# Cross-attention with image prompts: a new order of the pieces in a shared PSUM bank, and a Gram copy moved to GpSimd

**Trace summary.** The page is one execution under the profiler, slowest core; times in us unless marked ns, Lnnn a source line. Parts: engine busy times, 40 slices in busy tenths (PEclk is TensorE's granted clock), DMA queues, the critical chain, the costliest instruction groups (busy, mean ns, idle before and its releaser), DMA issues. The chain is left out here.

```text
span 1047.0 us, 24861 instructions
## 1 busy us (share of the span) xinstructions
PE 908.6 (87%) x6698; PEld 856.2 (82%) x6698; DVE 869.2 (83%) x4166; ACT 752.8 (72%) x2633; POOL 612.8 (59%) x553
## 2 busy tenths in 40 slices
PE   5588888889988888998888899888889988888995
PEld 4478888888888888888888888888888888888883
DVE  4668888888888888888888888888888888888883
ACT  3377777777777777777777777777778777777760
POOL 3436756656565665656566566666656666665351
PEclk9789999999999999999999999999999999999996
DMA  6434444434344443434444334454434444433310
GB/s 221 113 101 121 110 132 117 117 105 111 98 122 133 118 115 105 111 98 122 131 120 115 103 100 110 122 130 117 115 101 113 104 121 130 119 91 77 82 57 25
DMA packets 71258, 116.50 MB, mean 111 GB/s; under 512 B 15360, under 2 KB 45520, under 8 KB 71120
## 3 DMA queue, kind: packets, MB, share of 16 engines
q1 hardware_dynamic: 70592, 114.75, 41.0%
q10 hardware_dynamic: 528, 0.17, 0.1%
HBM read 41.79 MB, written 10.81 MB: 50 GB/s over the span
## 5 line engine op out<-in xcount | busy, mean ns | idle before, releaser
L663 ACT ACTIVATE prob<-scoresP,nm 128x116 f32<-128x116 f32 x1280 | 358.5, 381 | 0.0
L527 PE MATMUL yP<-rhs,probT 116*128 116x138 f32 x2560 | 354.1, 280 | 0.1
L527 PEld LDWEIGHTS yP<-rhs,probT 116*128 116x128 f32 x2560 | 324.4, 190 | 1.7 <-issue 0.5
L839 DVE SCALAR_TENSOR_TENSOR yp<-yP,prob 128x116 f32<-128x116 f32 x1280 | 277.5, 272 | 39.6 <-PE yP L527 39.1
L1104 POOL TENSOR_TENSOR rnorm<-norm2c,expo 128x24 f32<-128x24 f32 x64 | 226.1, 3533 | 93.7 <-DVE norm2c L891 91.8
L679 ACT ACTIVATE probT<-stP 116x512 f32<-116x512 f32 x320 | 196.8, 615 | 63.6 <-PE stP L513 63.6
L806 DVE TENSOR_REDUCE nm<-scoresP 128x4 f32<-128x464 f32 x320 | 203.1, 635 | 41.4 <-PE scoresP L488 37.2
L513 PE MATMUL stP<-qs,ks 100*116 100x256 f32 x640 | 141.3, 302 | 15.1 <-ACT nmT L672 9.5
L488 PE MATMUL scoresP<-ks,qs 96*128 96x240 f32 x640 | 136.1, 294 | 6.4 <-ACT prob L663 4.6
L660 ACT COPY sip<-scoresP 128x16 f32<-128x16 f32 x320 | 58.6, 183 | 111.9 <-DVE nm L806 111.8
L401 PE MATMUL sharedP<-xhi,Wqhi 128*128 128x256 f32 x288 | 87.3, 308 | 46.4 <-DVE y_both L957 36.7
(11 more groups left out here) (132 smaller groups left out, 1930.6 us busy)
## 6 DMA issues: line engine op xcount, KB each, us to landing
xT<-in_xt SPq DMA_DIRECT2D x32, 384.0 KB, 3.3
qs<-qhi SPq DMA_DIRECT2D x128, 96.0 KB, 2.1
ks<-kdhi SPq DMA_DIRECT2D x128, 90.0 KB, 2.1
xn_both<-in_x SPq DMA_DIRECT2D x32, 320.0 KB, 4.2
out_y<-y_both SPq DMA_DIRECT2D x32, 320.0 KB, 2.3
qs<-qhi SPq DMA_DIRECT2D x128, 64.0 KB, 2.4
cT<-in_ctxt SPq DMA_DIRECT2D x32, 240.0 KB, 3.3
ks<-kdhi SPq DMA_DIRECT2D x128, 60.0 KB, 2.0
```

The source lines that it names most:

```text
L527: last = mm(yP[u % 2][:, q, h * YW:(h + 1) * YW], probT[:, u % 2, h, q * P:(q + 1) * P], rhs[b % 2][:, PAIR_AT[u], h * ZW:h * ZW + YW], st ...
L663: last = nc.scalar.activation(prob[:, u, k, :], sc[:, k, 0:T], ACT.Exp, bias=nm[:, u // HALF, k // 2, k % 2, u % HALF:u % HALF + 1])
L839: last = v.scalar_tensor_tensor(yp[:, 2 * q + h, :], yP[u % 2][:, q, at:at + T], 1.0, prob[:, u, 2 * q + h, :], ALU.mult, ALU.mult, accum_ ...
```

**Timings so far.**

- median of three runs: 1049.06 us
- the profiled execution: 1048.83 us, its span 1047.0 us
- TensorE busy (weight loads): 908.6 us, 87% (856.2 us, 82%)
- VectorE busy: 869.2 us, 83%
- ScalarE busy: 752.8 us, 72%
- GpSimd busy: 612.8 us, 59%
- mean granted TensorE clock: 0.976 of full

**Reference program.**

```python
q, k_t, v_t = heads(x @ W_q), heads(text @ W_k), heads(text @ W_v)
probs_t = softmax(q @ k_t.T * Dh**-0.5)
text_out = probs_t @ v_t
k_ip, v_ip = heads(ip @ W_k_ip), heads(ip @ W_v_ip)
sem = l2norm(probs_t @ text) @ l2norm(ip).T
probs_ip = softmax(q @ k_ip.T * Dh**-0.5 + 0.5 * sem) * spatial_mask
out = (text_out + probs_ip @ v_ip) @ W_out + b_out + x
```

**Patch.**

- `PIECES`: Q (`Q01`) now stands third, behind transposed K; the second projection half (`OUT1`) fourth, behind Q.
- ScalarE copies transposed K ahead of the unit's exponential; the high part of x and the copy of the last two output tiles (`TILES01`) come behind it.
- VectorE's operations of the image-prompt softmax and of the output are moved ahead of `y_times_p` or ahead of `evac_zlo` in their unit.
- A table of normalised prompt columns is made once (`ip_table`), and its columns are put into the V piece's operands; the products in `sharedP` are then already normalised. ScalarE copies them to `rhs`, and GpSimd repeats the first block nine times (`g_blocks`), where VectorE had copied and multiplied.
- Masked prompt keys are spread per batch by two GpSimd operations in place of six copies from a table.
- GpSimd's K blocks wait for the softmax of the image prompts of the same pass (`pip_done`).

```diff
-PIECES = [(K_ROWS, 1), (K_TRANSPOSED, 1), (OUT1, -3), (Q01, 2), (PIP, -2), (TILE2, -2), (TILES01, -2),
+PIECES = [(K_ROWS, 1), (K_TRANSPOSED, 1), (Q01, 2), (OUT1, -3), (PIP, -2), (TILE2, -2), (TILES01, -2),
           (VG, 1), (OUT0, -2), (Q2, 2)]
...
                 elif piece == VG:
                     wait(act, y_mm, UNITS * (b - 1))
-                    wait(act, g_spread, b)
                     copy(rhs[par][:, 0, ZW:YW], sharedP[0:T, 0:T])
-                    copy(ip_products[:], sharedP[0:T, T:T_ALL])
+                    both = rhs[par][:].rearrange("p j x -> p (j x)")[:, 0:2 * YW].rearrange("p (r x) -> p r x", r=2)
+                    copy(both[:, :, 0:N_IP], sharedP[0:T, T:T_ALL].unsqueeze(1).broadcast_to([T, 2, N_IP]))
...
-            BEFORE_EXP = (PIP, TILE2, TILES01)
+            BEFORE_EXP = (K_TRANSPOSED, PIP, TILE2)
...
                     if piece in BEFORE_EXP:
                         bank_piece(piece, b + off)
-                    if s == 0:
-                        split_x(b + 2)
                     exp_unit(*unit(b, s + 1))
...
                     if piece not in BEFORE_EXP:
                         bank_piece(piece, b + off)
+                    if s == 0:
+                        split_x(b + 2)
                     exp_transposed(*unit(b, s - 6))
...
-            def g_blocks(b):
-                par = b % 2
-                dve.wait_ge(*free_of(VG, b))
-                v.tensor_copy(rhs[par][:, 1:, ZW:YW], rhs[par][:, 0:1, ZW:YW].broadcast_to(
-                    [T, PAIRS - 1, T]))
-                for r in range(2):
-                    at = r * YW
-                    last = v.tensor_tensor(
-                        rhs[par][:, :, at:at + N_IP],
-                        ip_products[:].unsqueeze(1).broadcast_to([T, PAIRS, N_IP]),
-                        ipinv[0:T, b * N_IP:(b + 1) * N_IP].unsqueeze(1).broadcast_to([T, PAIRS, N_IP]),
-                        ALU.mult)
-                last.then_inc(g_spread, 1)
+            def ip_table():
+                dve.wait_ge(ip_inv, 1)
+                v.tensor_tensor(ipT, ipT, ipinv.broadcast_to([P, KE, B * N_IP]), ALU.mult).then_inc(ip_tables, 1)
+                dve.wait_ge(ip_tables, 1)
+                v.tensor_copy(ipnhi[:], ipT).then_inc(ip_tables, 1)
+                dve.wait_ge(ip_tables, 2)
+                v.tensor_tensor(ipnlo[:], ipT, ipnhi[:].bitcast(f32), ALU.subtract).then_inc(ip_tables, 1)
...
-                v.tensor_tensor(fscale[:].rearrange("p (q h) -> p q h", q=QB),
-                                frec[:].rearrange("p (q h) -> p q h", q=QB),
-                                smask[:].unsqueeze(2).broadcast_to([P, QB, H]), ALU.mult).then_inc(fscale_done, 1)
-                dve.wait_ge(fscale_done, b + 1)
                 if b >= 2:
                     dve.wait_ge(*mm_of(PIP, b - 2))
-                v.tensor_tensor(pip[b % 2][:].rearrange("p q (h n) -> p (q h) n", n=N_IP), fexp[:],
-                                per_head(fscale), ALU.mult).then_inc(pip_done, 1)
+                for q in range(QB):
+                    heads = slice(q * H, (q + 1) * H)
+                    last = v.scalar_tensor_tensor(pip[b % 2][:, q].rearrange("p (h n) -> p h n", n=N_IP),
+                                                  fexp[:, heads], smask[:, q:q + 1],
+                                                  frec[:, heads].unsqueeze(2).broadcast_to([P, H, N_IP]),
+                                                  ALU.mult, ALU.mult)
+                last.then_inc(pip_done, 1)
...
                     row_max(*unit(b, s + 1))
+                    if s == 2:
+                        ip_probs(b - 2)
                     if s in (3, 8):
                         max_high(b, s // HALF)
+                    if s == 4:
+                        low_pip(b - 2)
                     y_times_p(*unit(b, s - 8))
                     if s in (3, 8):
                         max_low(b, s // HALF)
+                    if s == 3:
+                        output(b - 3, 1)
+                    if s == 5:
+                        low_output(b - 2, TILE2)
+                    if s == 6:
+                        low_output(b - 2, TILES01)
+                    if s == 8:
+                        output(b - 2, 0)
                     evac_zlo(*unit(b, s - 8))
...
-                    if s == 2:
-                        ip_probs(b - 2)
-                        output(b - 3, 1)
...
+            def ip_context(b):
+                if b == 0:
+                    pool.wait_ge(ip_tables, 3)
+                cols = slice(b * N_IP, (b + 1) * N_IP)
+                g.tensor_copy(cvhi[:, :, T:T_ALL], ipnhi[:, :, cols].bitcast(f32))
+                g.tensor_copy(cvlo[:, :, T:T_ALL], ipnlo[:, :, cols].bitcast(f32))
                 pool.wait_ge(context_low, b + 1)
-                g.tensor_tensor(cvlo[:, :, 0:T_ALL], clo[:].bitcast(f32),
-                                twice_text[:].unsqueeze(1).broadcast_to([P, KE, T_ALL]), ALU.mult
+                g.tensor_tensor(cvlo[:, :, 0:T], clo[:].bitcast(f32), clo[:].bitcast(f32), ALU.add
                                 ).then_inc(context_twice, 1)
+
+            def g_blocks(b):
+                pool.wait_ge(*free_of(VG, b))
+                for at, n in ((ZW, T + N_IP), (0, N_IP)):
+                    last = g.tensor_copy(rhs[b % 2][:, 1:, at:at + n],
+                                         rhs[b % 2][:, 0:1, at:at + n].broadcast_to([T, PAIRS - 1, n]))
+                last.then_inc(g_spread, 1)
...
             def k_blocks(b):
                 pool.wait_ge(*free_of(K_TRANSPOSED, b))
+                wait(pool, pip_done, b - 2)
...
-                for m in range(KC):
-                    g.tensor_copy(kdhi[:, m, :, T:T_ALL], kdiphi[:, m, :, cols].bitcast(f32))
-                    last = g.tensor_copy(kdlo[:, m, :, T:T_ALL], kdiplo[:, m, :, cols].bitcast(f32))
-                last.then_inc(kd_ready, 1)
+                spread(kdhi[:, :, :, T:T_ALL], kiphi[:, :, cols].bitcast(f32), N_IP)
+                spread(kdlo[:, :, :, T:T_ALL], kiplo[:, :, cols].bitcast(f32), N_IP).then_inc(kd_ready, 1)
...
                 low_q(b + 1, Q2)
+                if b > -1:
+                    g_blocks(b)
                 divide(b - 2)
                 k_blocks(b + 1)
                 if b == -1:
                     ip_root()
+                    ip_context(0)
...
                 split_context(b + 2)
+                ip_context(b + 2)
```

More of the change, by code:

```diff
@@ L92, in cross_attention @@
         cvhi, cvlo = sb("cvhi", [P, KE, T_ALL + C], f32r), sb("cvlo", [P, KE, T_ALL + C], f32r)
-        chi, clo = cvhi[:, :, 0:T_ALL], sb("clo", [P, KE, T_ALL], f32r)
-        twice_text = sb("twice_text", [P, T_ALL])
+        chi, clo = cvhi[:, :, 0:T_ALL], sb("clo", [P, KE, T], f32r)
         ident, ones = sb("ident", [P, P]), sb("ones", [P, P])
@@ L99, in cross_attention @@
         expo = sb("expo", [P, 1])
-        ipinv = sb("ipinv", [P, B * N_IP])
         ipnorm = sb("ipnorm", [P, 1])
-        kdiphi = sb("kdiphi", [P, KC, 2, B * N_IP], f32r)
-        kdiplo = sb("kdiplo", [P, KC, 2, B * N_IP], f32r)
-        vip = sb("vip", [B * N_IP, 2, C], f32r)
+        kiphi = sb("kiphi", [P, KC, B * N_IP], f32r)
+        kiplo = sb("kiplo", [P, KC, B * N_IP], f32r)
+        ipnhi = sb("ipnhi", [P, KE, B * N_IP], f32r)
+        ipnlo = sb("ipnlo", [P, KE, B * N_IP], f32r)
         xT = [sb(f"xT{i}", [P, KC, S]) for i in range(2)]
@@ L118, in cross_attention @@
         k_rows = klo[0:T].rearrange("p m t -> p (m t)").bitcast(f32)[:, 0:C]
-        ip_products = sb("ip_products", [T, N_IP])
         kdhi, kdlo = sb("kdhi", [P, KC, 2, T_ALL], f32r), sb("kdlo", [P, KC, 2, T_ALL], f32r)
@@ L143, in cross_attention @@
         fused = sb("fused", [P, QB * H, N_IP])
-        fmax, fsum, frec, fscale = (sb(n, [P, QB * H]) for n in ("fmax", "fsum", "frec", "fscale"))
+        fmax, fsum, frec = (sb(n, [P, QB * H]) for n in ("fmax", "fsum", "frec"))
         fsh = sb("fsh", [P, QB * H, N_IP])
@@ L164, in cross_attention @@
         kipT = early(yp, KC, B * N_IP)
-        kiphi, kiplo = (early(prob, KC, B * N_IP, 3 * KE * C + KC * B * N_IP * i).bitcast(f32r) for i in range(2))
+        ipinv = early(prob, 1, B * N_IP, 3 * KE * C)
         Wq, Wvi, Wo = early(y_both, KC, CP), early(on_both, KE, C), early(xn_both, KC + 1, C)
+        vip = early(on_both, 2, C).bitcast(f32r)
         scoresP = [ps(f"scoresP{i}", [P, 512]) for i in range(2)]
@@ L193, in cross_attention @@
         ip_norm_mm, ip_k_mm, ip_v_mm = sem("ip_norm_mm"), sem("ip_k_mm"), sem("ip_v_mm")
-        kip_split, kdip_ready = sem("kip_split"), sem("kdip_ready")
+        kip_split = sem("kip_split")
         ip_floor, ip_inv, kip_ready, vip_ready = (sem("ip_floor"), sem("ip_inv"), sem("kip_ready"),
@@ L205, in cross_attention @@
                                                  sem("vbd_ready"))
-        q_low, g_spread = sem("q_low"), sem("g_spread")
```

(69 more changed lines are left out.)

**After the run.** The edit cost 0.89% of the run time.

The changed kernel takes 1058.00 us (median of five runs, 1056.72 to 1061.73) against 1049.39 us for the kernel before (five runs). The ratio is 1.0089, 95% interval 1.0063 to 1.0114: it is slower by 0.9%. The profiled execution took 1058.44 us, its span 1056.6 us.

What follows compares the result with a forecast made beforehand. The prediction took TensorE as the limit in the steady passes: 2.62 - 0.5 = 2.1 us, times 32 passes is 68 us; 1049 - 68 + 2 = 983, put at 980 us for smaller waits, range 955 to 1010.

Steps and rivals of the forecast that it cites:

- The waits that should go: TensorE's stands at two shared-bank pieces, 1.36 us (second-half add) and 1.26 us (transposed K copies) per pass, would be relieved.
- The step that failed: Steady passes: of 2.62 us of TensorE waits, 0.5 us is given back, leaving 2.1 us gained per pass.
- The term for x: Q comes one unit earlier and needs VectorE's low half of x: 0.5 us per pass allowed for it.
- freed VectorE time would give earlier row maxima: Steady passes: the 3.9 us taken off VectorE count only through earlier row maxima, as VectorE is not TensorE's average limit.
- VectorE's relief: Per pass VectorE loses 2.9 us of Gram copy and multiplies, and about 1 us of softmax multiply and scale step.
- the strongest way to a slower kernel: GpSimd's long copy locks out VectorE, stack transfers come late: 3 us new waits against 2.6 gained per pass, 1061 us.
- A slower kernel: Whole kernel slower than the kernel before: chance 0.09, against 0.88 for faster by over 0.3%.
- The prologue: Before the steady passes: a new wait for the normalised table, estimated at 2 us.
- two further waits at the bank: No term of their own; freed VectorE time may remove a few smaller waits, so 983 us was put at 980.

**Why the prediction was wrong.**

**The kernel got slower by 0.9% (1058.00 against 1049.39 us) because each pass got two new gates, one behind the other, in front of the TensorE matmuls that need the row maxima.** These waits, and the half clock behind the first, took back all that the shared bank had gained.

The first gate is ScalarE's copy of the transposed row maxima, for which TensorE stands 1.69 us in each pass. The copy is queued behind an exponential that waits for VectorE, and VectorE is late because its operations on the maxima now run beside GpSimd's masked spreads of K. With the spreads left out the stand was 0.37 us; with the copy ahead of the exponential it was gone.

The second gate is the transfer of the same maxima. The new order puts the add of the second projection half one unit later, and SyncE's queue issues the output store, which waits for that add, ahead of this transfer. With the order alone put into the kernel before, the transfer made TensorE wait 2.2 us per pass and the kernel took 1103.47 us. In the changed kernel the first gate comes earlier and hides most of the second; 0.3 us a pass is left of it.

Opening one gate alone gave 1065.97 us (the copy ahead of the exponential) or 1054.84 us (the store and two loads behind the transfer). With both opened the same kernel took 1008.23 us.

**The waits that should go, went.** The prediction counted 1.36 us per pass for the add and 1.26 us for ScalarE's copies of transposed K, 2.62 us in all; neither is in the waits after.

**The step that failed: of the 2.62 us only 0.5 us was given back, for the low half of x, and no new wait was expected for the row maxima.** The term for x was right (0.5 us per pass). The waits for the maxima had been 0.3 us and became 1.69 us at their copy and 0.3 us at their transfer. So TensorE stood 2.5 us in a pass where it had stood 2.9: 0.4 us gained and not 2.1. The prediction said that freed VectorE time would give earlier row maxima; the row maximum for which the exponential ahead of that copy waits came later. It also looked only at the pieces in the shared bank, and not at who else waits for the add: the store is its second reader, and everything behind the store in the queue hangs on it. In the kernel before the add started 5.7 us ahead of the copy of the maxima and their transfer was issued 1.0 us behind it; in the changed kernel these are 3.6 and 2.2 us.

**The clock took the rest.** Nothing in the prediction dealt with a falling clock: the kernel before had a granted clock of 1.00 in all steady passes, with its two stands of 1.25 and 1.36 us. Behind most stands of 1.69 us the changed kernel ran some 3.4 us at 1.2 GHz, and these passes took 30.8 to 31.0 us. Six that began at full clock took 30.2 to 30.4 us, although TensorE then reached the transfer of the maxima too early and waited 0.8 to 1.0 us for it. The kernel before took 30.5 us a pass. So the two gates alone would have left a small gain, and about half a microsecond of half clock per pass turned it into a loss. With the store and loads behind the transfer, where no second wait follows, the same stand cost more clock time: 30.85 us a pass where the clock fell, 29.8 where it did not.

**VectorE's relief was over-sized.** The prediction took 3.9 us per pass off VectorE. Its busy time fell from 26.66 to 25.97 us in 31 us. The Gram copy and its multiplies went (GpSimd's copy took 1.40 us, 1.5 to 2 had been estimated), and the softmax multiply went from one of 1.40 us to two of 0.30 us. But the cast of the maxima, their low part, the floor and `cosn` grew (177 to 527 ns, 175 to 393, 177 to 587, 307 to 1204), because GpSimd's K blocks, with the low part of Q behind them, and its Gram copy now run beside them. In one pass of the changed kernel:

```profile
359.67 1.35 POOL L996 TENSOR_TENSOR kdhi<-khi,headmask 128x696 fp32r<-128x696 f32 x1
360.17 0.88 DVE L815 CAST nm_parts<-nm 128x20 fp32r<-128x20 f32 x1
...
360.97 1.35 POOL L996 TENSOR_TENSOR kdlo<-klo,headmask 128x696 fp32r<-128x696 f32 x1
...
361.76 0.60 DVE L821 TENSOR_TENSOR nm_parts<-nm,nm_parts 128x20 fp32r<-128x20 f32 x1
...
362.95 1.09 DVE L871 SCALAR_TENSOR_TENSOR floor<-zlo 128x12 f32<-128x12 f32 x2
...
364.22 0.62 DVE L802 TENSOR_REDUCE nm<-scoresP 128x4 f32<-128x464 f32 x1
...
365.91 0.34 ACT L670 CAST nmT<-stP 20x256 fp32r<-20x256 f32 x1
```

The cast ends 0.03 us behind the first spread and the low part 0.04 us behind the second, and so in every pass from 300 to 920 us. The row maximum at 364.22 is what ScalarE's exponential waits for, and the copy that TensorE needs is queued behind the exponential (365.91 us).

Part of this was there before the change. The softmax multiply, whose 1.40 us the prediction took as its cost, ran beside the spread of kdlo in the kernel before:

```profile
504.90 1.35 POOL L1010 TENSOR_TENSOR kdlo<-klo,headmask 128x696 fp32r<-128x696 f32 x1
505.03 1.40 DVE L926 TENSOR_TENSOR pip<-fexp,fscale 128x160 f32<-128x160 f32 x1
```

The new line that holds GpSimd's K blocks until that multiply is done freed the multiply and moved the spreads onto the row maxima, on which TensorE waits. With the line taken out the cast was back at 178 ns, but the two multiplies took 974 ns each, and the kernel 1066.11 us.

The Trainium skill, page "SBUF — State Buffer", section "SBUF: two separate sides", says that VectorE and GpSimd share one pair of ports as an exclusive lock: whichever starts first, a GpSimd operation or a VectorE operation that has two SBUF inputs or runs in a two-port mode, holds the pair for the whole instruction. For the spreads the trace agrees, by the ends above. It does not for every GpSimd operation: the second cast of each pass ran in 177 ns in the midst of a power of 2.9 us.

"GpSimd's long copy locks out VectorE's operations" was named in the prediction as the strongest way to a slower kernel, with late stack transfers. The contention was real, but what made the row maxima late was mostly the spreads; the long copy held up `cosn`, and the late transfer was that of the row maxima. A slower kernel was given too small a chance.

**The prologue was near.** An estimated 2 us; at the first steady mark it is 2.6 us. The new table is queued behind eight memsets on VectorE, and TensorE stands 12.79 us for what is built from it, besides 4.85 us earlier; the kernel before had two stands of 5.8 and 5.6 us there.

**What the change was worth with both gates opened.** With the copy early and the store and loads late the kernel took 1008.23 us, 41.6 us less than the kernel before on that chip (1049.83 us): 1.3 us per pass, where 2.1 us had been forecast. Most of the difference is in two further waits at the bank that the prediction put at nothing, for VectorE's low parts of the output tiles (0.42 us a pass) and of the image-prompt probabilities (0.37 us).

**What to carry to other kernels.**

- When an operation moves later, list all that wait for its result, the DMA queue too: a queue that issues in order makes everything behind a waiting store as late as the store. Put the transfer that a near matmul needs ahead of stores that nobody needs soon.
- Two gates in a row hide each other: opening one shows little (here -3 and +8 us), opening both 50 us. When an experiment makes a wait vanish and the time stays, look at what the same instruction waits for next.
- Work moved to GpSimd, or moved in time on it, can hold up VectorE's operations beside it: read the mean of VectorE's small operations, not only the sum, and see that none of them is on the way to a near matmul.
- Before counting on an operation's time, look what runs beside it: a multiply of 1.40 us lay beside a GpSimd spread, and away from it the same work took two operations of 0.30 us.

**What was not expected of the hardware.**

TensorE's clock fell to 1.2 GHz in the midst of passes in which the engine was busy over 90% of the time. What went before was a stand: 1.69 us in the changed kernel, and 1.4 to 2.7 us where the spreads were left out. With the spreads left out the passes with some 3.4 us at 1.2 GHz took mostly 31.1 to 31.3 us and those without 29.2 to 29.7 us, both at stands of 1.4 to 1.9 us, so there one fall costs some 1.6 us; with the store and loads behind the transfer it cost 1.05 us (30.85 against 29.8), and in the changed kernel half a microsecond, as another wait became longer when the clock stayed full. But not each such stand brought the clock down: with K blocks not held for the softmax, stands of 1.5 to 2.4 us passed in most of the passes at full clock, and in the changed kernel itself six of 1.69 us did. There the half-clock stretch began 1.4 us behind the end of the first such stand, then from pass to pass 0.1 or 0.2 us sooner down to 0.2 us, and the pass after that had none; with the store and loads behind the transfer it went the same way. In the steady passes of the kernel before, with stands up to 1.45 us, and of the kernel with both gates opened, with none over 0.7 us, it stayed full. What decides between falling and not falling at the same stand is open, and no run shows what the clock does when TensorE is kept busy through the stand.

An issue on SyncE's queue took 0.4 to 0.9 us in these timelines, and not by its size: 0.40 us for the output store of 320 KB, 0.70 us for the 20 rows of maxima. With the copy ahead of the exponential, the nine issues ahead of the transfer of the maxima took 5.7 us, over twice the 2.6 us that the transfer itself needed from issue to use.
